# Product-key feed-forward on eight cores: routing that begins 2.25 tiles ahead of the products instead of three

## The chip, the cores and the metric

The program runs on the 8 cores of one Trainium2 chip, the same program on each with its own slice of work. The time is device microseconds of the slowest core. The engines of a core have a short name each in the profile: PE is TensorE (matmuls; PEld its weight loads), DVE is VectorE, ACT is ScalarE, POOL is GpSimd, SP is SyncE, which here only issues transfers.

## The reference

The program is a chain of six blocks. Two of them, the first and the third, are the product-key feed-forward that this case is about; the others (a gated recurrent block, two mixtures of experts, an attention) are untouched.

```python
def _L0_ffn_ref(inputs, gamma, beta, w_q, keys, key_in, key_out):
    ...
    q = (xn @ w_q.T).reshape(b, n, 2, h, kd).transpose(2, 0, 1, 3, 4)
    sim = jnp.einsum('pbnhd,hkpd->pbnhk', q, keys)
    s, i = jax.lax.top_k(sim, k)
    ...
    all_scores = (sx[..., :, None] + sy[..., None, :]).reshape(b, n, h, k * k)
    all_idx = (ix[..., :, None] * nk + iy[..., None, :]).reshape(b, n, h, k * k)
    scores, pk = jax.lax.top_k(all_scores, k)
    idx = jnp.take_along_axis(all_idx, pk, axis=-1)
    w_down = key_in[idx]
    w_up = key_out[idx]
    o = jnp.einsum('bnd,bnhkd->bnhk', inputs, w_down)
    o = jax.nn.gelu(o, approximate=False) * jax.nn.softmax(scores, axis=-1)
    return jnp.einsum('bnhk,bnhkd->bnd', o, w_up)

x = x + 0.5 * _L0_ffn_ref(_layernorm(x, axis=-1), ...)
x = x + _L0_attn_ref(_layernorm(x, axis=-1), ...)
x = x + 0.5 * _L0_ffn_ref(_layernorm(x, axis=-1), ...)
...
```

There are 8 heads, 64 sub-keys in each of two halves, 4096 experts of width 256, and the best 8 of each head are used. The kernel gathers nothing: it multiplies each token with all 4096 keys and weighs the products with a matrix A, which is zero outside the chosen experts.

## The kernel before

`peer_ffn` is called twice. The call `peer0` handles all 32 tiles of 128 tokens, `peer1` only 16. Each has a part a, which normalizes and folds weights, and a part b, which is the loop over tiles (tiles of the program named `peer0b_...` and `peer1b_...`). The diff touches part b and two lines around it.

In part b every engine runs its own instruction queue, and the order in each is written out by hand: a function `step(t, ...)` is laid down for t from -LEAD to NT-1, and within it there are 8 slots, g = 0 to 7, one for each group of 512 experts. I write (t, g) for slot g of step t. Steps below zero only fill the pipeline. The work of a tile is this.

- **Similarities** (PE, L661 and L663): two halves of 512 columns each into `psS`; ACT copies each into `sim` (L773).
- **Picks** (DVE, L823 to L886): `picks(u, g)` finds the best 8 of each half and head (L823), their indices (L827), all 64 sums (L829), the best 8 of them (L834), exponents for ACT (L837), their places (L840), and from these, by comparing and masking (L843 to L862), the two coordinates and the weight of each choice, `cat` (L867 to L886). ACT converts the indices, `topf` (L752, L753), and takes the exponential, `ex` (L766), for which it loads its table for exp and then, for the next gelu, the other one.
- **Turn** (PE, L672): `cat` is transposed into `psS`; ACT spreads it into `catT` (L744).
- **Factors** (DVE, L806, L808, L811, L813): two one-hot factors, `left` and `right`, in two halves of 64 tokens with four instructions each.
- **Build** (PE, L647): four pieces of A from the factors through the one buffer `psA`, each copied out by ACT (L761, A_ready).
- **Experts** (PE, L606): 24 matmuls in each slot, into one of three banks of `psO`; ACT takes the gelu (L733); DVE multiplies by A, the **product** (L788); ACT copies the high half (L712); the low half is made either by DVE (`low`, L892, for the slots in VEC_LOWS) or by a subtraction on PE (L616) and a copy on ACT (L717).
- **Combine** (PE, L631): 12 matmuls per slot, three slots behind; DVE adds the result to x (`add_x`, L899) and takes row statistics (L904).

In peer0 only, 16 pieces of the output keys are also split into two halves during the filling steps, by SP (load), ACT (L705, L706) and POOL (L555); `SPLITS` says at which slots. Where a DVE instruction reads what the one just ahead of it wrote, the code puts `dve.drain()` between them, which lets the writer finish first. It is not among the instructions that the listings here show.

Before the first product, (0, 0), DVE has run the picks of tiles 0, 1 and 2 whole, both halves of the factors of tile 0 and the first half of tile 1's.

## Time and profile before

| | us |
|---|---|
| time before, median of 3 runs (range) | 2619.97 (2558.93 to 2685.69) |
| profiled execution, its own time | 2559.06 |
| its span, slowest core (core 1) | 2557.1 |
| spans of the eight cores | 2546.3 to 2557.1 |

A span goes from a core's first to its last instruction; the profiled execution took 1.96 us more than its longest span. In the timelines a row gives the start, the duration, engine, line and operation, what is written and read, and in brackets how long the engine was idle before it and what ended that. Durations overlap by a little where an engine starts one instruction ahead of the end of the last; the distance between two starts is what an instruction costs in a full queue. On PE the ends are modelled.

### The profile page before, as it was taken

The numbers are of one execution on the slowest core, as the hardware profiler recorded it, in microseconds if no ns is written. First come the engines' busy times: TensorE is split into PE (matmuls) and PEld (weight loads), VectorE is DVE, ScalarE is ACT, GpSimd is POOL, SyncE is SP. The second block draws the span as 40 slices with busy tenths as digits, with TensorE's granted clock in tenths as the row PEclk, the third lists the DMA queues.
The fourth block names the chain that finished last, engine by engine and source line by source line (L and its number), as shares of the span: only waits on it lengthen the run. The fifth ranks groups of instructions, "written<-read, shape, count | busy, mean of one in ns | idle before, by whom it ended". The sixth has DMA issues, their size and how long they took to land. (4 is left out here: it accounts for less than half of the span.)

```text
span 2557.1 us, 76098 instructions; the slowest of 8 cores (2546.3 to 2557.1 us)
## 1 busy us (share of the span) xinstructions
PE 2268.0 (89%) x31292; PEld 1652.3 (65%) x31292; DVE 2170.2 (85%) x6855; ACT 1499.5 (59%) x2452; POOL 209.2 (8%) x192
## 2 busy tenths in 40 slices
PE   4489999999999999967999874899999989769996
PEld 3168888888888888944666551788888864422223
DVE  7799999999999999559898857999999747669965
ACT  3566667777767767655666542677777640127771
POOL 2300000000000000012343420000000000010000
PEclk8589999999999999988999975999999989869998
DMA  8401000000000000010000043000000010021101
GB/s 224 124 38 73 7 7 7 9 7 7 7 7 7 7 7 5 3 58 1 1 1 1 1 112 105 5 7 9 7 7 5 3 35 1 27 81 40 40 17 48
DMA packets 64186, 73.71 MB, mean 29 GB/s; under 512 B 31264, under 2 KB 55904, under 8 KB 62560
## 3 DMA queue, kind: packets, MB, share of 16 engines
q1 hardware_dynamic: 63840, 68.85, 9.2%
q8 instruction: 247, 4.05, 0.6%
q14 instruction: 99, 0.81, 0.1%
HBM read 49.65 MB, written 19.19 MB: 27 GB/s over the span
## 5 line engine op out<-in xcount | busy, mean ns | idle before, releaser
L606 PE MATMUL peer0b_psO<-peer_yTp,peer_keyin 128*128 128x128 f16 x6144 | 386.3, 220 | 2.1 <-DVE peer0b_GP L892 2.1
L606 PEld LDWEIGHTS peer0b_psO<-peer_yTp,peer_keyin 128*128 128x128 f16 x6144 | 365.9, 98 | 31.6 <-DVE peer0b_GP L892 3.1
L631 PE MATMUL peer0b_psX<-peer_keyout,peer0b_GP 128*128 128x256 f16 x3072 | 378.1, 273 | 0.0
L631 PEld LDWEIGHTS peer0b_psX<-peer_keyout,peer0b_GP 128*128 128x128 f16 x3072 | 285.1, 98 | 33.1
L733 ACT ACTIVATE peer0b_G<-peer0b_psO 128x512 f32<-128x512 f32 x256 | 152.8, 597 | 183.1 <-PE peer0b_psO L606 181.9
L788 DVE TENSOR_TENSOR peer0b_psO<-peer0b_G,peer0b_A 128x512 f32<-128x512 f32 x256 | 177.0, 692 | 32.3 <-ACT peer0b_G L733 32.3
L606 PE MATMUL peer1b_psO<-peer_yTp,peer_keyin 128*128 128x128 f16 x3072 | 193.8, 220 | 2.2 <-DVE peer1b_GP L892 2.2
L712 ACT ACTIVATE peer0b_GP<-peer0b_psO 128x512 f16<-128x512 f32 x256 | 152.0, 594 | 74.2 <-DVE peer0b_psO L788 73.3
L606 PEld LDWEIGHTS peer1b_psO<-peer_yTp,peer_keyin 128*128 128x128 f16 x3072 | 183.5, 98 | 16.5 <-DVE peer1b_GP L892 3.2
L631 PE MATMUL peer1b_psX<-peer_keyout,peer1b_GP 128*128 128x256 f16 x1536 | 188.9, 273 | 0.0
L2233 ACT ACTIVATE attb_pt<-attb_psE 128x512 f32<-128x512 f32 x256 | 139.1, 602 | 79.5 <-PE attb_psE L2177 79.1
L2272 DVE TENSOR_REDUCE attb_mx<-attb_psA 128x1 f32<-128x512 f32 x256 | 158.2, 679 | 22.7 <-PE attb_psA L2166 20.0
L631 PEld LDWEIGHTS peer1b_psX<-peer_keyout,peer1b_GP 128*128 128x128 f16 x1536 | 142.7, 98 | 16.6
L806 DVE TENSOR_TENSOR peer0b_left<-peer0b_iota,peer0b_catT 128x4096 f16<-128x4096 f16 x64 | 146.1, 2283 | 0.0
L761 ACT ACTIVATE peer0b_A<-peer0b_psA 128x1024 f32<-128x1024 f32 x128 | 139.4, 1089 | 9.8 <-PE peer0b_psA L647 8.6
L733 ACT ACTIVATE peer1b_G<-peer1b_psO 128x512 f32<-128x512 f32 x128 | 76.4, 597 | 96.0 <-PE peer1b_psO L606 95.4
L647 PE MATMUL peer0b_psA<-peer0b_right,peer0b_left 64*128 64x32 f16 x8192 | 123.8, 174 | 4.8 <-DVE peer0b_right L813 3.6
L2166 PE MATMUL attb_psA<-attb_ka,attb_qa 96*128 96x512 bf16 x256 | 105.5, 419 | 25.3 <-DMA attb_ka<-k_scratch 18.3
L647 PEld LDWEIGHTS peer0b_psA<-peer0b_right,peer0b_left 64*128 64x128 f16 x8192 | 111.1, 93 | 19.3 <-DVE peer0b_right L813 4.5
L661 PE MATMUL peer0b_psS<-peer_wcp,peer_yTp 128*128 128x512 f16 x384 | 103.2, 409 | 22.9 <-ACT peer0b_catT L744 9.6
L1115 PE MATMUL moe_psY<-moe_ewp,moe_yTp 128*128 128x512 f16 x480 | 112.4, 390 | 5.1 <-DVE all_x L1244 5.1
L788 DVE TENSOR_TENSOR peer1b_psO<-peer1b_G,peer1b_A 128x512 f32<-128x512 f32 x128 | 88.7, 693 | 32.3 <-ACT peer1b_G L733 32.3
(444 smaller groups left out, 4527.8 us busy)
## 6 DMA issues: line engine op xcount, KB each, us to landing
peer_yTp<-yT_scratch SPq DMA_DIRECT2D x48, 128.0 KB, 2.5
all_x<-in_x SPq DMA_DIRECT2D x4, 1024.0 KB, 12.2
peer0a_raw<-in_key_inT SPq DMA_DIRECT2D x16, 256.0 KB, 4.3
yT_scratch<-peer0a_yTh SPq DMA_DIRECT2D x16, 256.0 KB, 4.7
peer0b_G<-in_key_out SPq DMA_DIRECT2D x16, 256.0 KB, 3.5
keys_scratch<-peer_keyin SPq DMA_DIRECT2D x2, 2048.0 KB, 8.3
keys_scratch<-peer_keyout SPq DMA_DIRECT2D x2, 2048.0 KB, 8.1
peer_keyin<-keys_scratch SPq DMA_DIRECT2D x2, 2048.0 KB, 14.3
```

Source lines behind the costliest of these rows:

```text
L606: mm = pe.matmul(bank(t, g)[:, j * P:(j + 1) * P], keyin[:, kp, at:at + P], yTp[:, t % RT, yp, h, :], start=(j == 0 and h == 0 and n == 0) ...
L631: mm = pe.matmul(psX[:, k, 0:D], GP[:, g % RING, gp, j * P:(j + 1) * P], keyout[:, kp, jj * D:(jj + 1) * D], start=(jj == 0 and n == 0), s ...
L647: mm = pe.matmul(psA[:, s, n * NJ:(n + 1) * NJ], left[rows, h, m, :], right[rows, h, part, m, :], start=(part == 0), stop=(part == 1))
L712: act.activation(GP[:, g % RING, 0, :], bank(t, g), ACT.Copy).then_inc(high_ready, 1)
L733: act.activation(G[:, g % RING, :], bank(t, g), ACT.Gelu, scale=1 / KS).then_inc(gelu_done, 1)
L761: act.activation(dst, src, ACT.Copy, scale=PS / WS).then_inc(A_ready, 1)
L788: dve.tensor_tensor(bank(t, g), G[:, g % RING, :], A[:, k, g * JG:(g + 1) * JG, :].rearrange("p j n -> p (j n)"), ALU.mult).then_inc(prod_ ...
L806: dve.tensor_tensor(cells(left[:, h]), count(P), row(0, P), ALU.is_equal)
L1115: mm = pe.matmul(psY[:, u % 2, a, :], yTp[:, k, yp, 2 * tp + a, h, :], ewp[:, wp, h, ep * 2 * D:(ep + 1) * 2 * D], start=(h == 0 and q == ...
L2166: pe.matmul(psA[:, slot, :], qa[0:ROWS, v % RQ, st * P:(st + 1) * P], ka[0:ROWS, v % RQ, kb * 512:(kb + 1) * 512], start=True, stop=True). ...
L2233: act.activation(pt[:, (ST * n + t) % RP, kb, :], psE[:, at % 3, :], ACT.Exp, scale=SCALE).then_inc(exp_ready, 1)
L2272: dve.tensor_reduce(mx[:, t, kb:kb + 1], psA[:, i % SLOTS, :], AX_X, ALU.max).then_inc(slot_read, 1)
```

## The change

LEAD goes from 4 to 3, so there are three filling steps instead of four. The ring of inputs keeps its length of 5 (`RT = LEAD + 2`). The picks of a tile are cut into the same eight stages at other borders. Stages 0 and 1 (best 8, their indices) of tile t+3 stay in step t, at slots 6 and 7; stages 2 to 7 of tile t+2 take slots 0 to 5. Both halves of the factors of tile t+1 now stand in slots 0 to 5 of step t. Turn moves from slot 1 to slot 7; the four builds from slots 1, 3, 5, 7 to slots 4, 5, 7, 7, the last one behind everything else of the slot; the similarities, their copies, the exponential, `catT` and `topf` shift with them. The DVE makes the low halves of slots 0, 2, 3, 5 instead of 1, 2, 4, 5. The splits of peer0's keys go to other slots, nine of them to (-3, 7).

There are two more drains in a tile's picks: one ahead of the sums of stage 2, one ahead of the multiplication of stage 5.

```diff
-    LEAD = 4
+    LEAD = 3
...
-        RT = LEAD + 1
+        RT = LEAD + 2
...
-            SPLITS = {(-LEAD, NG - 1): 4, (1 - LEAD, 0): 2, (1 - LEAD, 1): 2, (1 - LEAD, 2): 2,
-                      (2 - LEAD, 0): 3, (2 - LEAD, 1): 3}
+            SPLITS = {(-LEAD, NG - 1): 9, (1 - LEAD, 4): 3, (2 - LEAD, 1): 2, (2 - LEAD, 2): 2}
...
-            VEC_LOWS = (1, 2, 4, 5)
+            VEC_LOWS = (0, 2, 3, 5)
...
-                            if g == 1 and has(t + 2):
+                            if g == 7 and has(t + 2):
                                 turn(t + 2)
-                            if g % 2 == 1 and has(t + 1):
-                                build(t + 1, g // 2)
+                            if g in (4, 5, 7) and has(t + 1):
+                                build(t + 1, (4, 5, 7).index(g))
...
-                            if g in (3, 5) and has(t + LEAD):
-                                similarities(t + LEAD, g // 5)
+                            if g in (2, 4) and has(t + LEAD):
+                                similarities(t + LEAD, g // 4)
                             if has(before(t, g, 1)[0]) and before(t, g, 1)[1] in LOWS:
                                 subtract(*before(t, g, 1))
+                            if g == 7 and has(t + 1):
+                                build(t + 1, 3)
...
+                        elif stage == 2:
+                            dve.drain()
                             dve.tensor_tensor(pair, top[:, 0:H, :].unsqueeze(3).broadcast_to([P, H, K, K]),
...
-                        elif g == 5:
+                        elif stage == 5:
                             dve.wait_ge(topf_ready, u + 1)
+                            dve.drain()
...
-                            if g < 3 and has(t + 1):
-                                factors(t + 1, 1, g, 1 - k)
-                            if 4 <= g < 7 and has(t + 2):
-                                factors(t + 2, 0, g - 4, k)
-                            if g == LAG + 2 and (has(t - 1) or has(t + 3)):
+                            if g == 0 and has(t + 2):
+                                picks(t + 2, 2)
+                            if g < 6 and has(t + 1):
+                                factors(t + 1, g // 3, g % 3, 1 - k)
+                                if g % 3 == 2:
+                                    factors(t + 1, g // 3, 3, 1 - k)
+                            if g == LAG + 2 and has(t - 1):
                                 dve.drain()
-                                if has(t - 1):
-                                    row_stats(t - 1)
-                            if has(t + 3):
-                                picks(t + 3, g)
+                                row_stats(t - 1)
+                            if 0 < g < 6 and has(t + 2):
+                                picks(t + 2, g + 2)
+                            if g >= 6 and has(t + 3):
+                                picks(t + 3, g - 6)
```

The DVE queue in the loop of peer0, from the end of one tile's picks over the first product of the next step (the first row with L788 below). Before:

```order
L886 TENSOR_TENSOR peer0b_cat<-peer0b_wt,peer0b_cat 128x128
L788 TENSOR_TENSOR peer0b_psO<-peer0b_G,peer0b_A 128x512
L806 TENSOR_TENSOR peer0b_left<-peer0b_iota,peer0b_catT 128x4096
L823 MAX peer0b_top<-peer0b_sim 128x8 x16
L788 TENSOR_TENSOR peer0b_psO<-peer0b_G,peer0b_A 128x512
L808 TENSOR_TENSOR peer0b_spot<-peer0b_iota,peer0b_catT 128x1024
L827 MAX_INDEX peer0b_topi<-peer0b_top,peer0b_sim 128x8 x16
L829 TENSOR_TENSOR peer0b_pairs<-peer0b_top 128x512
```

After, the same stretch; its lines are numbered by the new file (L893 is L886, L793 L788, L899 L892, L828 L823, L832 L827, L836 L829, L811 L806):

```order
L893 TENSOR_TENSOR peer0b_cat<-peer0b_wt,peer0b_cat 128x128
L793 TENSOR_TENSOR peer0b_psO<-peer0b_G,peer0b_A 128x512
L899 TENSOR_TENSOR peer0b_GP<-peer0b_psO,peer0b_GP 128x512
L828 MAX peer0b_top<-peer0b_sim 128x8 x16
L793 TENSOR_TENSOR peer0b_psO<-peer0b_G,peer0b_A 128x512
L832 MAX_INDEX peer0b_topi<-peer0b_top,peer0b_sim 128x8 x16
L793 TENSOR_TENSOR peer0b_psO<-peer0b_G,peer0b_A 128x512
L836 TENSOR_TENSOR peer0b_pairs<-peer0b_top 128x512
L840 MAX peer0b_best<-peer0b_pairs 128x8 x8
L842 TENSOR_TENSOR peer0b_expo<-peer0b_best 128x64
L811 TENSOR_TENSOR peer0b_left<-peer0b_iota,peer0b_catT 128x4096
```

What moved: `cat` used to be complete right ahead of the product of slot 0; now it is complete ahead of that of slot 6, and two products, a low half, the best-8 search and the index search lie between it and the product of slot 0.

The PE queue around the end of a step. Before, from the experts of slot 7 over those of the next slots 0 and 1 to the turn (L672) and the first build (L647):

```order
L606 MATMUL peer0b_psO<-peer_yTp,peer_keyin 128x128 x24
L647 MATMUL peer0b_psA<-peer0b_right,peer0b_left 128x32 x64
L631 MATMUL peer0b_psX<-peer_keyout,peer0b_GP 128x256 x12
L616 MATMUL peer0b_psO<-peer0b_GP,peer0b_neg_ident 128x512
L606 MATMUL peer0b_psO<-peer_yTp,peer_keyin 128x128 x24
L631 MATMUL peer0b_psX<-peer_keyout,peer0b_GP 128x256 x12
L616 MATMUL peer0b_psO<-peer0b_GP,peer0b_neg_ident 128x512
L606 MATMUL peer0b_psO<-peer_yTp,peer_keyin 128x128 x24
L672 MATMUL peer0b_psS<-all_ident,peer0b_cat 128x128 x4
L647 MATMUL peer0b_psA<-peer0b_right,peer0b_left 128x32 x64
```

After, from the experts of slot 7 (L605) to those of the next slot 0:

```order
L605 MATMUL peer0b_psO<-peer_yTp,peer_keyin 128x128 x24
L671 MATMUL peer0b_psS<-all_ident,peer0b_cat 128x128 x4
L646 MATMUL peer0b_psA<-peer0b_right,peer0b_left 128x32 x64
L630 MATMUL peer0b_psX<-peer_keyout,peer0b_GP 128x256 x12
L615 MATMUL peer0b_psO<-peer0b_GP,peer0b_neg_ident 128x512
L646 MATMUL peer0b_psA<-peer0b_right,peer0b_left 128x32 x64
L605 MATMUL peer0b_psO<-peer_yTp,peer_keyin 128x128 x24
```

What moved: the turn and the last two builds of A now stand between the experts of slot 7 and those of slot 0, whose product needs the whole of A.

## Rows read from the trace of the kernel before

**Rows 1.** The page's first part: busy time (share of the span), instructions.

```profile
PE 2268.0 (89%) x31292; PEld 1652.3 (65%) x31292; DVE 2170.2 (85%) x6855; ACT 1499.5 (59%) x2452; POOL 209.2 (8%) x192
```

**Rows 2.** Window of peer0's loop: length, DVE busy, clock, DMA share, GB/s.

```profile
400.00:1000.00 600.00, 575.84 (x2207) 1.00 0.03 7
```

**Rows 3.** Waits in 400 to 1000 us, DVE's longest: total us, times, longest.

```profile
DVE peer0b_right L811 <- issue: 0.4, 1, 0.4
```

**Rows 4.** Timeline of DVE, one step of peer0's loop.

```profile
402.21 0.69 DVE L788 TENSOR_TENSOR peer0b_psO<-peer0b_G,peer0b_A 128x512 f32<-128x512 f32 x1
402.81 0.68 DVE L892 TENSOR_TENSOR peer0b_GP<-peer0b_psO,peer0b_GP 128x512 f16<-128x512 f32 x1
...
409.46 0.40 DVE L899 SCALAR_TENSOR_TENSOR all_x<-peer0b_psX,all_x 128x256 f32<-128x256 f32 x1
...
410.38 2.28 DVE L806 TENSOR_TENSOR peer0b_left<-peer0b_iota,peer0b_catT 128x4096 f16<-128x4096 f16 x1
412.74 0.18 DVE L843 TENSOR_SCALAR peer0b_rank<-peer0b_pick 128x64 uint16<-128x64 uint16 x1
...
414.89 0.68 DVE L808 TENSOR_TENSOR peer0b_spot<-peer0b_iota,peer0b_catT 128x1024 f16<-128x1024 f16 x1
...
439.74 0.40 DVE L899 SCALAR_TENSOR_TENSOR all_x<-peer0b_psX,all_x 128x256 f32<-128x256 f32 x1
```

**Rows 5.** Timeline of DVE, filling steps of peer1 and its first product.

```profile
1561.03 0.67 DVE L829 TENSOR_TENSOR peer1b_pairs<-peer1b_top 128x512 f32<-128x512 f32 x1
...
1569.80 2.12 DVE L823 MAX8 peer1b_top<-peer1b_sim 128x8 f32<-128x64 f32 x16
1575.11 0.67 DVE L829 TENSOR_TENSOR peer1b_pairs<-peer1b_top 128x512 f32<-128x512 f32 x1
...
1610.60 0.69 DVE L788 TENSOR_TENSOR peer1b_psO<-peer1b_G,peer1b_A 128x512 f32<-128x512 f32 x1
```

**Rows 6.** Timeline of PE, peer1: a build and 48 expert matmuls at half clock.

```profile
1611.29 1.04 PE L647 MATMUL peer1b_psA<-peer1b_right,peer1b_left 64*128 64x32 f16 x64
...
1612.66 4.55 PE L606 MATMUL peer1b_psO<-peer_yTp,peer_keyin 128*128 128x128 f16 x48
```

**Rows 7.** Timeline of ACT, filling steps of peer0: key splits.

```profile
88.44 0.62 ACT L705 ACTIVATE peer_keyout<-peer0b_G 128x512 f16<-128x512 f32 x1
...
99.81 0.61 ACT L706 ACTIVATE peer0b_G<-peer0b_G 128x512 f32<-128x512 f32 x1
```

**Rows 8.** Timeline of DVE, peer0: best-8 search of tile 1, first product.

```profile
107.70 2.12 DVE L823 MAX8 peer0b_top<-peer0b_sim 128x8 f32<-128x64 f32 x16
...
149.49 0.69 DVE L788 TENSOR_TENSOR peer0b_psO<-peer0b_G,peer0b_A 128x512 f32<-128x512 f32 x1
```

**Rows 9.** Timeline of PE and ACT around a turn and a build, peer0's loop.

```profile
424.22 0.39 PE L672 MATMUL peer0b_psS<-all_ident,peer0b_cat 128*128 128x128 f16 x4
424.54 0.97 PE L647 MATMUL peer0b_psA<-peer0b_right,peer0b_left 64*128 64x32 f16 x64
425.44 1.48 PE L631 MATMUL peer0b_psX<-peer_keyout,peer0b_GP 128*128 128x256 f16 x12
425.54 1.02 ACT L761 ACTIVATE peer0b_A<-peer0b_psA 128x1024 f32<-128x1024 f32 x1
...
426.76 0.38 PE L616 MATMUL peer0b_psO<-peer0b_GP,peer0b_neg_ident 128*128 128x512 f16 x1
426.97 1.50 PE L606 MATMUL peer0b_psO<-peer_yTp,peer_keyin 128*128 128x128 f16 x24
```

**Rows 10.** Timeline, end of peer0's loop: DVE at (29, 0), PE build of (29, 7), last add.

```profile
1029.18 0.69 DVE L788 TENSOR_TENSOR peer0b_psO<-peer0b_G,peer0b_A 128x512 f32<-128x512 f32 x1
...
1049.48 0.96 PE L647 MATMUL peer0b_psA<-peer0b_right,peer0b_left 64*128 64x32 f16 x64
...
1105.31 0.42 DVE L899 SCALAR_TENSOR_TENSOR all_x<-peer0b_psX,all_x 128x256 f32<-128x256 f32 x1 [5.04 <-PE peer0b_psX L631]
```

**Rows 11.** Window, end of peer0's loop: PE, PEld, DVE, ACT, POOL busy.

```profile
1038.95:1064.72 25.77, 25.77 (x547) 23.45 (x545) 16.83 (x23) 14.74 (x25) 0.00 (x0) 1.00 0.01 3
```

More of the change, by code:

```diff
@@ L736, in step @@
                                 high(*before(t, g, 1))
-                            if g == 2 and has(t + 2):
-                                v = t + 2
+                            if g == 0 and has(t + 1):
+                                v = t + 1
                                 act.wait_ge(cat_turned, v + 1)
@@ L747, in step @@
                                 ins.then_inc(catT_ready, 1)
-                            if g == 3 and has(t + 3):
-                                act.wait_ge(sim_used, t + 4)
+                            if g == 1 and has(t + 2):
+                                act.wait_ge(sim_used, t + 3)
                                 turned = topf[:].rearrange("p k r -> p r k")
@@ L814, in factors, with picks @@
                                               ).then_inc(factors_ready, 1)
-                    def picks(u, g):
-                        if g == 0:
+                    def picks(u, stage):
+                        if stage == 0:
                             for r in range(2 * H):
@@ L823, in picks @@
                                 dve.max(top[:, r, :], sim[:, r * NK:(r + 1) * NK])
-                        elif g == 1:
+                        elif stage == 1:
                             dve.drain()
@@ L852, in picks @@
                             dve.tensor_tensor(hv, hv, of, ALU.mult)
-                        elif g == 6:
+                        elif stage == 6:
                             for width in (K // 2, K // 4):
@@ L910, in step @@
                                 add_x(t - 1, 1 - k)
-                            if g == 3 and has(t + 1):
-                                factors(t + 1, 1, 3, 1 - k)
-                            if g == 7 and has(t + 2):
-                                factors(t + 2, 0, 3, k)
                             if has(t):
```

36 lines of the change are left out of this document (19 added, 17 removed).

## The prediction

> **What bounds the kernel now.** I read the page's busy shares first: PE 89% and DVE 85% of the span, ACT far behind [rows 1]. Shares do not say which of the two sets the pace, so next came the windows of the product-key loop. In 600 us of peer0 the DVE is busy for 575.84 [rows 2]. Then the waits of the same stretch: the DVE's longest is 0.4 us, once, put down to issue [rows 3]. So all its idle time is the small gap at a drain, and the DVE never waits for anybody; its queue is the bound of the loop. From one `add_x` to the next, that is one step, it takes 439.74 - 409.46 = 30.28 us [rows 4]. PE keeps close behind and has little to spare.
>
> At the two ends it is different. Before the first product the DVE works alone through picks and factors; the first product comes at 149.49 in peer0 [rows 8] and at 1610.60 in peer1 [rows 5]. After the last picks PE is the bound: in a step of 25.77 us it is busy throughout while the DVE has only 16.83 us of work [rows 11]. So the change is to be read in three places: filling, loop, end.
>
> I cost a DVE instruction by the distance of starts. The product at 402.21 lasts 0.69 but the next one starts 0.60 later [rows 4]: 0.09 of overlap. `left` started at 410.38 and lasted 2.28, and the instruction behind the drain starts at 412.74, 0.08 after its end [rows 4]. A drain so costs 0.09 + 0.08 = 0.17 us.
>
> **Filling: a gain.** Two pieces of DVE work go from before the first product to behind it. Stages 2 to 7 of one tile's picks: the same stages of tile 0 of peer1 run alone from 1561.03 to 1569.80, 8.77 us [rows 5]. Half a tile's factors: `left` 2.28 - 0.09 = 2.19, `spot` 0.68 and its two like, each less 0.09, plus a drain of 0.17 [rows 4]: 4.15 by the rounded costs. Together 12.9 us.
>
> Peer1: the DVE would be free for the first product at 1610.60 - 12.9 + 2 x 0.34 (two extra drains in each of two tiles) = 1598.4. But now `cat` of tile 1 is complete only 5.31 us before that (the best-8 and index searches of tile 2, 1569.80 to 1575.11 [rows 5]), and behind it on PE stand the turn (about 0.65 to the end of its issue at half clock), a build of 1.04, a copy of 1.02 on ACT, a build of 1.04 (PE may not write `psA` before the copy) and then the 24 expert matmuls of (0, 0), half of 4.55 = 2.3 [rows 6, 9]; a gelu of 0.6 and hand-overs of some 0.3 follow: 6.95 us. The product therefore waits for PE and ACT, not for the DVE: 1598.4 - 5.3 + 6.95 = 1600.0, a gain of 10.6.
>
> Peer0: nine key pieces now stand together on ACT, ahead of `topf` and `ex` of tile 0 and of the first similarity copy of tile 1. Nine pieces took from 88.44 to 99.81 + 0.61 = 100.4, a similarity copy among them; they were paced by loads and POOL [rows 7]. Started at 92.4, behind the second similarity copy of tile 0, they end at 104.4; `topf` (0.7), table and exponential (1.6) and the copy (0.5) end at 107.2, PE needs 3.4 for the second half at half clock, and the copy is there at 111.2. The DVE's last eight searches then end at 112.2, against 107.70 + 2.1 = 109.8 [rows 8]: 2.4 late. First product: 149.49 - 12.9 + 2.4 + 0.34 (tile 0's drains lie in the wait) + 1.64 (the same chain as in peer1) = 141.0, a gain of 8.5. The transfer of `yTp` for tile 3, no longer loaded in part a, stands behind the key loads on SP and lands some 30 us before step 0 wants it: nothing. Sum of the filling: -19.1 us, between -5 (all taken by ACT and PE at half clock) and -25.8 (all of 12.9, twice).
>
> **Loop: a loss.** Same instructions, two more drains per tile: 2 x 0.17 = 0.34 us. The step is DVE-bound from 0 to 28 in peer0 and 0 to 12 in peer1: 42 x 0.34 = +14.3. Its cover: none, since the DVE is the bound.
>
> Does the new order make the DVE wait? The tightest place is the product of slot 0. With `cat` complete at time 0, the DVE has the product of slot 6 and a low half (1.2), the two searches (5.31) and the product of slot 7 (0.6): it arrives at 7.1. On the other side: turn to build 0.06 + 0.32, build 0.97, copy from 1.4 to 2.4; PE meanwhile the combine (1.32) and the subtraction (0.21), to 2.8; last build to 3.8; copy to 4.9; a low half (0.5) and the gelu (0.6) on ACT, 6.0 [rows 9]. The experts of slot 0 end at 5.2, ahead of the gelu. So 1.1 us are left, and the DVE does not wait. Queued behind the turn's new wait on PE are both builds and everything of the next slot; I take PE to stand there for about 1.5 us per step, which is its spare time, now gathered in one place. At slots 1 and 3 the similar sums leave 1 us and more.
>
> **End: part of the gain goes back.** The picks of the last tile now end six slots later, at (29, 5). Up to there the DVE has, from (29, 0): six products and three low halves, 9 x 0.60; two halves of factors, 2 x 4.15; the picks, 8.77 + 0.34; `add_x` 0.3 and statistics 0.5: 23.6 us. Then PE, which stands at the turn of (29, 7): turn and one build, 1.28, and after that what it does in the kernel before from 1049.48, where the experts of (29, 7) are through, to the last add at 1105.31 [rows 10]: 55.8. That makes 23.6 + 1.3 + 55.8 = 80.7 after (29, 0), against 1105.31 - 1029.18 = 76.1 [rows 10]. Loss 4.6 per call, +9.2; bounds +2 and +16 (PE lead at the turn one slot more or less, 2.7 us, and its stalls).
>
> **Sum.** -19.1 + 14.3 + 9.2 = +4.4 us on the profiled execution's 2559.06: **2563.5 us**. That execution agrees with the lowest of the three runs shown (2558.93); their median is 2619.97, and I forecast a run like the profiled one.
>
> **A rule that speaks otherwise.** The rows above show a product starting 0.60 us after one that lasts 0.69, and 0.08 of gap behind a drain [rows 4]. The Trainium skill, "VectorE: DVE Perf Modes", section "The DRAIN you can't avoid", says that a flush follows every DVE operation and "the next op does not start until the 8-stage pipe empties". By that rule an explicit drain finds an empty pipe and costs nothing, the loop term is 0 and the sum 2549; the overlap in the rows speaks against it.
>
> **The rivals.**
> 1. *Drains are free*, because what is paid at the two new places is saved elsewhere: the new order puts different neighbours together, and I have no row for these two drains. For it: each drain's cost is known only from other pairs. Against: the 0.09 and 0.08 hold wherever I looked. The step stays 30.28; 2563.5 - 14.3 = 2549.
> 2. *A new wait at the product of slot 0* (the slower side). Turn, build, copy, build, copy, gelu is a chain through three engines that starts only when `cat` is done, where it used to have a step and more. It decides from 1.1 us beyond the 6.0 worked out. For it: six hand-overs, ACT also has the high half of slot 6 in between, and each tenth counts 42 times. Against: the sum above. At 2 us beyond, the DVE waits 0.9 per step: +38, 2601; at 1.5 beyond, 2580. Slower by over 2% (51 us) needs 2.3 us beyond.
> 3. *The head start is not had*: ACT's nine pieces and PE at half clock eat it, filling -5 instead of -19: 2578.
> 4. *The end costs nothing more and the filling gives all*: -25.8 + 14.3 + 4 = 2551.5.
>
> **Chances.** Forecast, within 8 us of 2563.5: 0.5. Rival 1 0.17, rival 4 0.08, rival 3 0.1, rival 2 0.15, of which 0.04 beyond 2%. Within 2% is about what a measurement of this kernel can tell from no change. The range runs from rival 1 with a good filling, 2545, to rival 2 at somewhat under 1 us per step, 2592. Faster by over 2% needs more than all the DVE work that is moved: 0.01; slower 0.04; same 0.95.
>
> **What would show it.** First product near 141 in peer0, and 10 to 11 us earlier after part a in peer1. Steps of 30.62 from `add_x` to `add_x` (30.28: rival 1; 31 and more with DVE waits at slot 0 on ACT's gelu or on A: rival 2). The interval between the `add_x` of steps 28 and 29 near 30, since the DVE then still has picks, where that of the kernel before is shorter than a step. PE waits at the turn on `cat`, 1 to 2 us per step. Wrong it would be if the DVE waits anywhere in the loop, or if the granted clock falls below 1.00 there.

## The result, and the profile after

The changed kernel takes 2577.06 us (median of 6 runs, 2573.92 to 2674.29). Against the kernel before, the ratio is **1.0067, 95% interval 1.0047 to 1.0087**: 12 to 22 us slower, which is under 2%. The program has a second, slower state of lower clock on some cores; runs in it are left out of every ratio here and below, and where too few others remained no ratio is given. I had forecast +4.4 us (1.0017), which lies outside the interval. The direction was right, and so was what bounds the loop. The size was not: all three terms were off, the price of the drains, the filling of peer0 and the end.

A whole span is a noisy measure here: between the two loops and behind them run blocks that the change does not touch, and the stretch between the loops took 436.5 to 443.7 us on the cores of the one trace and 438.7 to 448.5 on those of the other. So in all that follows I also use the **loop sum**: in each call the time from the first similarity matmul to the last `add_x`, both calls added, median of the eight cores. Before it is 1551.1 us, after it is 1567.0: +15.9.

| us, median of the cores | before | after | change | forecast |
|---|---|---|---|---|
| filling, peer0 / peer1 | 64.2 / 61.6 | 60.0 / 50.4 | -4.2 / -11.2 | -8.5 / -10.6 |
| product of slot 0 of step 0 to that of step 29 / 13, both calls (42 steps) | 1273.3 | 1292.7 | +19.4 | +14.3 |
| from there to the last `add_x`, peer0 / peer1 | 76.1 / 76.1 | 81.8 / 82.5 | +5.6 / +6.4 | +4.6 / +4.6 |
| 27 + 11 full steps, `add_x` to `add_x` | 1152.7 | 1170.7 | +17.9 | |
| last four intervals, peer0 / peer1 | 89.6 / 89.6 | 96.7 / 97.4 | +7.1 / +7.8 | |
| first product to first `add_x`, both | 93.6 | 92.0 | -1.5 | |
| first product to end, both | 1425.5 | 1456.9 | +31.3 | +23.5 (14.3 + 9.2) |

(Sums of medians differ from medians of sums by some tenths. The rows with a forecast are cut as the prediction cuts them. An interval goes from one `add_x` to the next. The last four intervals begin half a step before the product of step 29 or 13 and hold 1.5 us a call that the new order of the slots moves there.)

The page's first part, against [rows 1]:

```profile
PE 2261.8 (88%) x31292; PEld 1653.1 (64%) x31292; DVE 2186.4 (85%) x6855; ACT 1498.9 (58%) x2456; POOL 211.7 (8%) x192
```

The window of [rows 2]:

```profile
400.00:1000.00 600.00, 571.33 (x2161) 1.00 0.03 7
```

The waits of the same 600 us, against [rows 3]:

```profile
PE peer0b_psS L671 <- DVE peer0b_cat L893: 23.3, 19, 1.6
...
DVE peer0b_right L816 <- issue: 0.4, 1, 0.4
DVE peer0b_pairs L864 <- issue: 0.4, 1, 0.4
DVE peer0b_upper L869 <- issue: 0.4, 1, 0.4
DVE peer0b_pairs L859 <- issue: 0.4, 1, 0.4
```

DVE still waits for nobody. In the 600 us it gets through fewer instructions (2161 for 2207), since each step takes longer. Shared out over steps of 30.28 and 30.73 us, the windows give 29.1 us busy and 1.2 idle before, 29.3 and 1.5 after. A drain does both: it takes away the overlap of two neighbours, which then counts as busy time, and it leaves a small gap. PE now stands 1.2 us a step at the turn, for `cat` (23.3 us in 19 waits). The step itself, DVE on core 1, against [rows 4]:

```profile
531.43 0.42 DVE L906 SCALAR_TENSOR_TENSOR all_x<-peer0b_psX,all_x 128x256 f32<-128x256 f32 x1
531.76 0.69 DVE L793 TENSOR_TENSOR peer0b_psO<-peer0b_G,peer0b_A 128x512 f32<-128x512 f32 x1
532.36 0.68 DVE L899 TENSOR_TENSOR peer0b_GP<-peer0b_psO,peer0b_GP 128x512 f16<-128x512 f32 x1
...
546.37 0.68 DVE L793 TENSOR_TENSOR peer0b_psO<-peer0b_G,peer0b_A 128x512 f32<-128x512 f32 x1
547.14 0.69 DVE L836 TENSOR_TENSOR peer0b_pairs<-peer0b_top 128x512 f32<-128x512 f32 x1
...
562.16 0.42 DVE L906 SCALAR_TENSOR_TENSOR all_x<-peer0b_psX,all_x 128x256 f32<-128x256 f32 x1
```

A step is 30.73 us, 0.45 more than before (forecast 0.34). The product at 531.76 has no drain behind it and the next starts 0.60 later; the one at 546.37 has the new drain behind it, and the sums start 0.77 later: 0.17 for the drain. The second new drain stands between a `left` and the multiplication of stage 5. They start 2.36 apart, where a `left` without a drain behind it takes 2.20: 0.16.

The first products, timeline of DVE, against [rows 5] and [rows 8]:

```profile
147.07 0.70 DVE L793 TENSOR_TENSOR peer0b_psO<-peer0b_G,peer0b_A 128x512 f32<-128x512 f32 x1 [3.25 <-ACT peer0b_G L742]
...
1618.78 0.70 DVE L793 TENSOR_TENSOR peer1b_psO<-peer1b_G,peer1b_A 128x512 f32<-128x512 f32 x1 [1.44 <-ACT peer1b_G L742]
```

In peer1 the product waits 1.44 us for the PE and ACT chain (forecast 1.64). In peer0 it waits 3.25, and comes at 147.07 instead of near 141 (1.3 us of that lie ahead of the call: its first similarities start at 86.1 on this core, not at 84.8). Most of the difference is ACT's table load for the gelu. In peer0 it starts when PE has ended the experts of slot 0 (1.70 us idle); in peer1 it ran while PE was still at them:

```profile
145.14 1.28 ACT L742 ACT_TABLE_LOAD   x1 [1.70 <-PE peer0b_psO L605]
...
1616.80 1.28 ACT L742 ACT_TABLE_LOAD   x1
```

From the end of these experts to the start of the gelu it is 1.38 us in peer0 and 0.04 in peer1. Peer0's queue has one wait more ahead of this gelu, for the key pieces; whether that is what holds the load back was not tested.

The end of peer0's loop, where [rows 10] and [rows 11] were. First PE, then DVE, then windows (length; busy of PE, PEld, DVE, ACT, POOL; PE's clock):

```profile
1063.58 0.40 PE L671 MATMUL peer0b_psS<-all_ident,peer0b_cat 128*128 128x128 f16 x4 [1.85 <-DVE peer0b_cat L893]
1063.91 0.99 PE L646 MATMUL peer0b_psA<-peer0b_right,peer0b_left 64*128 64x32 f16 x64
1064.83 2.74 PE L630 MATMUL peer0b_psX<-peer_keyout,peer0b_GP 128*128 128x256 f16 x12
1067.36 0.63 PE L615 MATMUL peer0b_psO<-peer0b_GP,peer0b_neg_ident 128*128 128x512 f16 x1
...
1068.84 1.51 PE L605 MATMUL peer0b_psO<-peer_yTp,peer_keyin 128*128 128x128 f16 x24
```

```profile
1071.01 0.70 DVE L793 TENSOR_TENSOR peer0b_psO<-peer0b_G,peer0b_A 128x512 f32<-128x512 f32 x1 [5.68 <-ACT peer0b_G L742]
```

```profile
1060.00:1064.00 4.00, 2.15 (x40) 1.85 (x38) 3.69 (x12) 1.10 (x2) 0.00 (x0) 1.00 0.00 0
1064.00:1068.00 4.00, 4.00 (x81) 2.65 (x81) 1.33 (x3) 1.62 (x2) 0.00 (x0) 0.57 0.01 4
1068.00:1072.00 4.00, 4.00 (x106) 3.59 (x107) 0.70 (x1) 3.06 (x5) 0.00 (x0) 1.00 0.02 4
```

PE is busy for 2.15 of 4 us, waits 1.85 for the last tile's `cat`, and then the granted clock is at 0.57 for 4 us, for the most part its lower level, 1.2 of 2.4 GHz: the combine takes 2.74 where one at full clock takes 1.48 [rows 9]. In the loop DVE has the next picks to do meanwhile; at the last turn it has nothing, and sits idle for 5.68 us.

Not every core loses the clock there. PE waited 1.85 or 1.86 us at this turn on all eight; the clock then fell on four of them in peer0 and on seven in peer1. On core 2 in peer0 it did not:

```profile
1062.14 0.40 PE L671 MATMUL peer0b_psS<-all_ident,peer0b_cat 128*128 128x128 f16 x4 [1.86 <-DVE peer0b_cat L893]
...
1063.37 1.48 PE L630 MATMUL peer0b_psX<-peer_keyout,peer0b_GP 128*128 128x256 f16 x12
```

From the turn to the last `add_x` it is 57.2 us on that core and 58.7 on core 1.

### The profile page after: what moved, and what is told of

The parts are those of the page before. It is cut to its first block and busy times, and to the rows that moved or that the text cites. A ratio compares the mean times of both kernels' runs of the same rounds, so it can differ in the third digit from the quotient of the medians.

```text
span 2580.4 us, 76188 instructions; the slowest of 8 cores (2563.4 to 2580.4 us)
## 1 busy us (share of the span) xinstructions
PE 2261.8 (88%) x31292; PEld 1653.1 (64%) x31292; DVE 2186.4 (85%) x6855; ACT 1498.9 (58%) x2456; POOL 211.7 (8%) x192
## 5 line engine op out<-in xcount | busy, mean ns | idle before, releaser
L605 PE MATMUL peer0b_psO<-peer_yTp,peer_keyin 128*128 128x128 f16 x6144 | 387.9, 220 | 0.0
L605 PEld LDWEIGHTS peer0b_psO<-peer_yTp,peer_keyin 128*128 128x128 f16 x6144 | 364.8, 98 | 22.4 <-issue 0.3
L793 DVE TENSOR_TENSOR peer0b_psO<-peer0b_G,peer0b_A 128x512 f32<-128x512 f32 x256 | 177.2, 692 | 27.6 <-ACT peer0b_G L742 27.6
L605 PE MATMUL peer1b_psO<-peer_yTp,peer_keyin 128*128 128x128 f16 x3072 | 194.2, 220 | 0.0
L605 PEld LDWEIGHTS peer1b_psO<-peer_yTp,peer_keyin 128*128 128x128 f16 x3072 | 182.7, 99 | 10.9 <-issue 0.2
L2278 DVE TENSOR_REDUCE attb_mx<-attb_psA 128x1 f32<-128x512 f32 x256 | 158.2, 681 | 22.2 <-PE attb_psA L2172 19.5
L726 ACT ACTIVATE peer0b_A<-peer0b_psA 128x1024 f32<-128x1024 f32 x128 | 130.8, 1022 | 69.0 <-PE peer0b_psA L646 68.8
L811 DVE TENSOR_TENSOR peer0b_left<-peer0b_iota,peer0b_catT 128x4096 f16<-128x4096 f16 x64 | 147.1, 2299 | 1.7 <-ACT peer0b_catT L753 1.7
L2172 PE MATMUL attb_psA<-attb_ka,attb_qa 96*128 96x512 bf16 x256 | 105.5, 419 | 24.5 <-DMA attb_ka<-k_scratch 17.9
L1562 PE MATMUL mix_psR<-mix_h1p,mix_wip 128*128 128x512 f16 x480 | 108.7, 388 | 6.3 <-POOL mix_h1p L1477 3.4
```

The costliest lines, as they stand in the source:

```text
L605: mm = pe.matmul(bank(t, g)[:, j * P:(j + 1) * P], keyin[:, kp, at:at + P], yTp[:, t % RT, yp, h, :], start=(j == 0 and h == 0 and n == 0) ...
L726: act.activation(dst, src, ACT.Copy, scale=PS / WS).then_inc(A_ready, 1)
L793: dve.tensor_tensor(bank(t, g), G[:, g % RING, :], A[:, k, g * JG:(g + 1) * JG, :].rearrange("p j n -> p (j n)"), ALU.mult).then_inc(prod_ ...
L811: dve.tensor_tensor(cells(left[:, h]), count(P), row(0, P), ALU.is_equal)
L1562: mm = pe.matmul(psR[:, at % PR, :], wip[:, wpart, hh, m * P:(m + 1) * P], h1p[:, hpart, hh, :], start=(hh == 0 and e == 0), stop=(hh == D ...
L2278: dve.tensor_reduce(mx[:, t, kb:kb + 1], psA[:, i % SLOTS, :], AX_X, ALU.max).then_inc(slot_read, 1)
```

## The experiments

Theory 1: DVE sets the loop, and what a step lost is the two drains. Rival A: drains are free and the new order, with PE's wait at the turn, costs it. Then two questions on the ends: why peer0's filling gained half of what was forecast (theory: GpSimd's pieces of keys slow DVE; rival D: the pieces' own chain), and why the end cost more (theory: PE's last turn). The table has every run: the step (median from `add_x` to `add_x`, peer0), filling and end (here the last four intervals) of both calls, the loop sum, and the ratio to the kernel before, run beside it.

| run | step | filling 0 / 1 | end 0 / 1 | loop sum | ratio (95%) |
|---|---|---|---|---|---|
| before | 30.28 | 64.2 / 61.6 | 89.6 / 89.6 | 1551.1 | 1 |
| after | 30.73 | 60.0 / 50.4 | 96.7 / 97.4 | 1567.0 | 1.0067 (1.0047 to 1.0087) |
| two_drains_fewer | 30.34 | 59.7 / 50.4 | 96.6 / 97.0 | 1547.9 | 1.0024 (0.9989 to 1.0060) |
| before_two_drains_more | 30.73 | 64.0 / 61.2 | 89.6 / 89.6 | 1570.8 | 1.0077 (1.0058 to 1.0096) |
| turn_after_combine | 30.73 | 57.2 / 49.1 | 95.2 / 95.6 | 1558.7 | none |
| five_drains_fewer | 29.81 | 59.3 / 49.8 | 94.5 / 94.4 | 1523.3 | 0.9871 (0.9848 to 0.9895) |
| before_three_drains_fewer | 29.76 | 63.5 / 60.2 | 89.6 / 89.6 | 1528.9 | 0.9896 (0.9808 to 0.9984) |
| pool_pieces_tiny | 30.73 | 54.5 / 50.7 | 95.8 / 96.2 | 1560.0 | none |
| pieces_moved | 30.72 | 61.2 / 48.0 | 96.2 / 97.6 | 1565.8 | none |
| drains_turn_pieces | 29.81 | 54.7 / 47.9 | 93.8 / 93.8 | 1516.0 | 0.9836 (0.9742 to 0.9930) |
| pieces_gated | 29.82 | 55.5 / 47.9 | 93.8 / 93.8 | 1516.3 | 0.9870 (0.9850 to 0.9890) |

For two_drains_fewer the row is of cores 2 to 5, since on the others PE ran slow through the first four steps of peer1.

**Two drains fewer.**

```diff
                         elif stage == 2:
-                            dve.drain()
                             dve.tensor_tensor(pair, ...)
...
                         elif stage == 2:      # of the factors
-                            dve.drain()
+                            if h == 0 or not has(u + 1):
+                                dve.drain()
```

> The changed kernel with two of VectorE's drains a tile taken out again: the one ahead of the sums of the eight best (the drain behind the eight best already lies between), and the one ahead of the second half's right factors (the drains of the tree sums, between it and the spots, cover it). Nothing else moves. Theory 1 (VectorE sets the step, and a drain costs it the 0.15 to 0.18 us that its neighbours' starts show): the step goes from 30.73 to about 30.38 us, and the kernel loses 48 tiles x 2 x 0.17 = 16 us, so it comes out within 0.1% of the kernel before (ratio 1.0005, against 1.0067 for the change). Rival A (the next operation would have waited for the pipe anyway, and the 0.45 us a step that the changed loop has gained come from the new order, as from TensorE's 1.2 us wait at the turn): step 30.7, ratio still about 1.0065.

The same place as above in the changed kernel, DVE on core 5:

```profile
523.71 0.42 DVE L906 SCALAR_TENSOR_TENSOR all_x<-peer0b_psX,all_x 128x256 f32<-128x256 f32 x1
...
538.45 0.68 DVE L793 TENSOR_TENSOR peer0b_psO<-peer0b_G,peer0b_A 128x512 f32<-128x512 f32 x1
539.04 0.68 DVE L836 TENSOR_TENSOR peer0b_pairs<-peer0b_top 128x512 f32<-128x512 f32 x1
```

The sums now start 0.59 after the product, not 0.77. Of the two drains taken out, this one is new in the change; the other, ahead of a right factor, stood in both kernels, and there the starts go from 0.79 to 0.60. That is 0.37 of the 0.39 by which the step falls to 30.34. The 38 full steps take 1153.9 (before 1152.7), and the loop sum is 19.1 below the change and 3.2 below the kernel before. PE still waits at the turn (15.9 us in the same window, 20 times), in a loop that is nearly as fast as before: rival A is out. The ratio, 1.0024, agrees, but its interval is wide (0.9989 to 1.0060).

**The kernel before, two drains more.**

```diff
                                 if g - 1 in VEC_LOWS:
                                     low(t, g - 1)
+                                if g in (0, 7):
+                                    dve.drain()
```

> The kernel before, with two drains more per tile, behind VectorE's work of slots 0 and 7 (a product, written to PSUM), and nothing else changed: no shorter lead, no other order. Theory 1: 48 x 2 x 0.17 to 0.18 = 16 to 17.5 us more, step 30.28 -> 30.63, ratio 1.0065: as much as the whole change measured. Rival A (drains free, the order costs): ratio 1.000, step 30.28. Rival B (the loss of the change sits in its ends and fillings and drains count for half): about 1.003.

Step 30.73, loop sum +19.7, ratio 1.0077: two drains alone, in the old order and with the old lead, lose what the change lost in its steps. Rival A (1.000) and rival B (1.003) are out. The drain behind the product of slot 0, ahead of a `left`, cost more than the rest, DVE on core 5:

```profile
516.60 0.69 DVE L788 TENSOR_TENSOR peer0b_psO<-peer0b_G,peer0b_A 128x512 f32<-128x512 f32 x1
517.45 2.29 DVE L806 TENSOR_TENSOR peer0b_left<-peer0b_iota,peer0b_catT 128x4096 f16<-128x4096 f16 x1 [0.16 <-issue]
```

0.85 from start to start, where 0.60 is usual: 0.25 for this drain. Behind the product of slot 7 it is 0.79 for 0.60, so 0.19. The two make up 0.44 of the 0.45 of the step.

**Five drains fewer.** Beside the two above:

```diff
                         elif stage == 4:
-                            dve.drain()
+                            if not has(u - 1):
+                                dve.drain()
...
                             dve.tensor_tensor(ixy[:]..., hot[:, 0], hot[:, 1], ALU.add)
-                            dve.drain()
-                            dve.tensor_scalar(upper[:], ixy[:, 1, :], float(NJ), None, ALU.is_ge)
...
                             dve.reciprocal(inv[:], total[:])
+                            dve.tensor_scalar(upper[:], ixy[:, 1, :], float(NJ), None, ALU.is_ge)
...
-                                dve.drain()
+                                if not (has(t + 1) or has(t + 2)):
+                                    dve.drain()
                                 row_stats(t - 1)
```

The second row of `cat`, which reads `upper`, moves behind the weights, past the next drain.

> The changed kernel with five drains a tile fewer, 12 for 17: the two of the run with two fewer, the one ahead of the ranks (the one ahead of the right factors in the same slot covers it), the one ahead of the row's statistics (those of the tree cover it), and the one between the tree's last sum and the comparison that follows it, which moves behind the reciprocal, past a drain that is there anyway. Theory 1: 48 x 5 x 0.17 = 41 us less (36 to 43 by 0.15 to 0.18 each), step 29.88, ratio to the kernel before 0.991 (0.990 to 0.993). Rival A (drains free): ratio 1.0067. Rival C (TensorE, busy 0.92 of a step, or the chain from the routing to the product of slot 0, which had 1.1 us to spare, is next in line): the first two or three drains count, the rest turns into waits of VectorE, step 30.2 to 30.4, ratio near 0.998.

DVE on core 5, one step:

```profile
516.25 0.42 DVE L905 SCALAR_TENSOR_TENSOR all_x<-peer0b_psX,all_x 128x256 f32<-128x256 f32 x1
...
546.06 0.42 DVE L905 SCALAR_TENSOR_TENSOR all_x<-peer0b_psX,all_x 128x256 f32<-128x256 f32 x1
```

29.81, a little under the expected 29.88, and a loop sum 43.6 below the change (41 expected). Over the 38 full steps it is 35.5 us, 0.19 per drain. DVE's waits in 400 to 1000 us are one of 0.4 at issue; PE is busy 594.6 of the 600 us there. So rival C, a new bound that swallows part of it, did not come, but PE is now next. At the last turn PE waits 1.3 us instead of 1.85, and the clock stays at 1.00 on all eight cores in both calls.

**The kernel before, three drains fewer**: the old lead with the same 12 drains.

```diff
                         elif stage == 2:      # of the factors
-                            dve.drain()
+                            if h == 1 and not has(u + 2) or h == 0 and not (has(u - 3) or has(u + 1)):
+                                dve.drain()
```

and `upper` moved as above.

> The kernel before (lead of three tiles, its order) with three drains a tile fewer, 12 for 15, as many as the run with five fewer of the changed kernel has: the two ahead of the right factors, covered by drains of the same or the slot before, and the one between the tree's last sum and the comparison. Theory 1 (0.184 us a drain in the step, as five fewer showed, 30.73 -> 29.81): step 29.73, loops 48 x 3 x 0.19 = 27 us shorter, ratio 0.989. The shorter lead itself is then the difference to the run with five fewer: by the fillings (-15) and ends (+10) of the first runs that one should be faster by about 4 us, so 0.987 there against 0.989 here. Rival E (the shorter lead is a loss by itself, drains apart): this run is faster than the one with five fewer.

The loop sum falls by 22.2 us where 27 were expected: the three drains taken out here were worth 0.17 each in a step. It is 1528.9 against 1523.3 with the shorter lead: **at an equal number of drains the new order with its shorter lead gains 5.5 us** (by cores 1525.7 to 1531.0 against 1519.9 to 1524.1). The step is even 0.05 longer with it, the fillings are 14.6 shorter and the ends 9.7 longer. Rival E is out by the loop sums; the two ratios alone could not tell it. The lead was not changed without the order, so what each does alone is not shown.

**Turn behind the combine.**

```diff
-                            if g == 7 and has(t + 2):
-                                turn(t + 2)
...
                                 subtract(*before(t, g, 1))
+                            if g == 7 and has(t + 2):
+                                turn(t + 2)
                             if g == 7 and has(t + 1):
                                 build(t + 1, 3)
```

> The changed kernel with TensorE's turn of tile t+2 in slot 7 moved behind the third build, the combine and the subtract of that slot, so that TensorE no longer stands 1.2 to 1.8 us a step waiting for the routing's last write. Theory 1 (VectorE sets the loop, so TensorE's wait costs nothing in it, but does in the last turn of each call, where VectorE then sat idle 5.68 us and the combine ran at half clock): step unchanged at 30.73, each call's end shorter by the 1.85 us of waiting and up to 1.5 us of half clock, so 3 to 7 us less in all, ratio 1.004 to 1.0055. Rival A (the wait at the turn is what the loop lost): step 30.3, 20 us less, ratio 0.999. Against both: the copy of the turned picks comes later and VectorE waits for it ahead of the left factors of slot 0, which would show as a wait at that line and a slower loop.

The last turn of peer0, PE on core 5, and the product behind it:

```profile
1056.12 1.48 PE L630 MATMUL peer0b_psX<-peer_keyout,peer0b_GP 128*128 128x256 f16 x12
1057.59 0.39 PE L615 MATMUL peer0b_psO<-peer0b_GP,peer0b_neg_ident 128*128 128x512 f16 x1
1057.82 0.39 PE L671 MATMUL peer0b_psS<-all_ident,peer0b_cat 128*128 128x128 f16 x4
```

```profile
1061.67 0.70 DVE L793 TENSOR_TENSOR peer0b_psO<-peer0b_G,peer0b_A 128x512 f32<-128x512 f32 x1 [3.57 <-ACT peer0b_G L742]
```

No wait, no half clock on any core, 3.57 us idle for 5.68. The ends get 1.5 and 1.8 us shorter, and the fillings 2.8 and 1.3, which I had not expected: in the filling a build of tile 0, too, stood behind the turn of tile 1. The wait of the first product falls from 3.25 to 1.00 in peer0 and from 1.44 to nothing in peer1. Loop sum -8.2. The step stays 30.73 although PE's wait at the turn is gone from the loop, which speaks against rival A again.

**GpSimd's pieces made small.** This kernel leaves out most of the low part of the output keys: GpSimd computes 16 columns of each piece's 512, the rest is zero.

```diff
-                                pool.tensor_tensor(piece_of(keyout, 1, i), G[:, i % RING, :], piece_of(keyout, 0, i),
+                                pool.tensor_tensor(piece_of(keyout, 1, i)[:, 0:16], G[:, i % RING, 0:16],
+                                                   piece_of(keyout, 0, i)[:, 0:16],
```

> The changed kernel in which GpSimd computes 16 of the 512 columns of each of the 16 pieces of the output keys' low part, so that its 1.13 us of work per piece shrinks to little; the rest of that low part is set to zero ahead of the pieces, so this part of the computation is left out. ScalarE's two passes over each piece, the loads and every order stay. Theory 1 (the filling of the first call gained 4.2 us where 8.5 were forecast, since GpSimd's pieces lie over VectorE's tensor operations of the picks and slow them: sums 1.62 us for 0.69, one-hot 1.49 for 0.69, weights 1.27 and 1.02 for 0.28 and 0.23, left factor 3.25 for 2.28): these rows go back to their lengths in the second call and the first product comes 4 to 6 us earlier after the first similarities (60.0 -> 55 or so). Rival D (ScalarE's 18 passes of the pieces ahead of the copy of the picks set it, 1.5 us of wait, and the DMA): the rows above shrink or not, but the first product moves under 2 us.

In the changed kernel, GpSimd and then DVE on core 1:

```profile
94.91 4.49 POOL L554 TENSOR_TENSOR peer_keyout<-peer0b_G,peer_keyout 128x512 f16<-128x512 f32 x4 [7.63 <-ACT peer0b_G L707]
...
105.35 2.30 POOL L554 TENSOR_TENSOR peer_keyout<-peer0b_G,peer_keyout 128x512 f16<-128x512 f32 x2 [0.37 <-ACT peer0b_G L707]
110.11 3.43 POOL L554 TENSOR_TENSOR peer_keyout<-peer0b_G,peer_keyout 128x512 f16<-128x512 f32 x3 [2.46 <-ACT peer0b_G L707]
```

```profile
98.33 1.62 DVE L836 TENSOR_TENSOR peer0b_pairs<-peer0b_top 128x512 f32<-128x512 f32 x1
...
107.05 1.16 DVE L859 TENSOR_TENSOR peer0b_pairs<-peer0b_pairs,peer0b_topf 128x1024 f16<-128x1024 f16 x1 [1.51 <-ACT peer0b_topf L762]
...
111.49 1.02 DVE L886 SCALAR_TENSOR_TENSOR peer0b_wt<-peer0b_ex,peer0b_inv 128x64 f32<-128x64 f32 x1
```

The same three with small pieces, DVE on core 5:

```profile
92.85 0.69 DVE L840 TENSOR_TENSOR peer0b_pairs<-peer0b_top 128x512 f32<-128x512 f32 x1
...
99.53 0.69 DVE L863 TENSOR_TENSOR peer0b_pairs<-peer0b_pairs,peer0b_topf 128x1024 f16<-128x1024 f16 x1 [1.76 <-ACT peer0b_topf L766]
...
102.54 0.22 DVE L890 SCALAR_TENSOR_TENSOR peer0b_wt<-peer0b_ex,peer0b_inv 128x64 f32<-128x64 f32 x1
```

Each DVE operation that met a piece lasted up to 1 us longer, and no longer does. What such operations last beyond their usual time adds up to 7.0 us in the changed kernel's filling (median of the cores), to nothing here, and to 2.5 us in the kernel before, whose pieces stood elsewhere. The first product comes 5.5 us earlier (60.0 to 54.5), so rival D (under 2 us) is out. Two waits stay: 1.76 for `topf` behind ACT's nine pieces, and 3.25 for the gelu behind its table load. So GpSimd's work over DVE's is the larger cause of the miss in the filling, and the table load the other.

**Pieces moved, and pieces gated.** Two attempts to use that.

```diff
-            SPLITS = {(-LEAD, NG - 1): 9, (1 - LEAD, 4): 3, (2 - LEAD, 1): 2, (2 - LEAD, 2): 2}
+            SPLITS = {(-LEAD, 5): 2, (-LEAD, NG - 1): 4, (1 - LEAD, NG - 1): 5, (2 - LEAD, NG - 1): 5}
```

> The changed kernel with the 16 pieces of the output keys placed otherwise in the filling: 2 ahead of the first tile's second copy of similarities, 4 behind it, 5 each in slot 7 of the next two steps, where VectorE runs the maxima and their indices, instead of 9, 3, 2, 2. Theory 1 (GpSimd's pieces slow VectorE's tensor operations but not its maxima and index searches, whose rows have one length with and without them; the copy of the picks stands behind the nine pieces): the wait of 1.51 us for the copied picks goes, most of the lengthened rows too, and the first product comes 3 to 5 us earlier, all else equal: 60.0 -> 56, the whole 0.1 to 0.2% below the change. Rival D (the pieces wait for their loads wherever they stand): the filling stays within 1.5 us, or grows where the copies of similarities now wait for a load.

It failed: 61.2 for 60.0. ACT reaches slot 7 before DVE has finished its slot 5, so five pieces began over the routing's last writes, GpSimd, then DVE on core 1, with the first product last:

```profile
105.72 4.49 POOL L554 TENSOR_TENSOR peer_keyout<-peer0b_G,peer_keyout 128x512 f16<-128x512 f32 x4 [7.84 <-ACT peer0b_G L707]
```

```profile
105.74 1.22 DVE L886 SCALAR_TENSOR_TENSOR peer0b_wt<-peer0b_ex,peer0b_inv 128x64 f32<-128x64 f32 x1
106.88 2.30 DVE L886 SCALAR_TENSOR_TENSOR peer0b_cat<-peer0b_ex,peer0b_inv 128x64 f16<-128x64 f32 x2
109.26 1.10 DVE L893 TENSOR_TENSOR peer0b_cat<-peer0b_wt,peer0b_cat 128x128 f16<-128x128 f32 x1
110.28 2.11 DVE L828 MAX8 peer0b_top<-peer0b_sim 128x8 f32<-128x64 f32 x16
...
146.91 0.70 DVE L793 TENSOR_TENSOR peer0b_psO<-peer0b_G,peer0b_A 128x512 f32<-128x512 f32 x1 [4.96 <-ACT peer0b_G L742]
```

The lengthening adds up to 8.1 us instead of 7.0. The wait for `topf` is gone, but the first product now waits 4.96 for ACT instead of 3.25.

**All three** (five drains, the turn, the pieces as moved):

> The changed kernel with all three: five drains fewer, the turn behind the combine, the pieces moved. Theory 1: the parts act at different places and add up, 43.8 us (loops of five fewer) + 8 (fillings and ends of the turn) + 3 to 5 (pieces) = 55 us below the change in the loops, step 29.81, ratio to the kernel before about 0.983 (0.981 to 0.986). Rival C (with the step at 29.8 TensorE or the chain from the turn is next): the step stays above 29.9 and VectorE shows waits in the loop, ratio 0.986 or more.

Loop sum 1516.0, 51.0 below the change and 35.1 below the kernel before (55 expected below the change; drains and turn alone gave 43.6 and 8.2, the pieces nothing more); the step 29.81, so rival C is out again. It has the shortest loop sum of all, though by only 0.3 us, and a ratio of 0.9836, whose interval (0.9742 to 0.9930) leaves open whether it is faster by 2%. Its spans are 2511.6 to 2520.4 us on the eight cores, against 2546.3 to 2557.1 before.

The same with the pieces held by a wait until `cat` of the first and of the second tile is written:

```diff
+            SPLITS = {(-LEAD, 5): 3, (-LEAD, NG - 1): 3, (2 - LEAD, 0): 5, (2 - LEAD, 4): 3, (2 - LEAD, NG - 1): 2}
...
+                        if t == 2 - LEAD and g in (0, NG - 1) and SPLIT_KEYS:
+                            act.wait_ge(cat_ready, 1 + g // 7)
```

> The run with drains, turn and pieces again, the 16 pieces placed by what VectorE does at the time: 3 behind the first copy of similarities and 3 behind the second (VectorE waits or runs maxima), 5 held until the first tile's routing is written (VectorE then runs the next tile's maxima and index searches), 3 over the left factor and an index search, 2 held until the second tile's routing is written. In the run with the pieces merely moved they had begun one or two operations too early, over the routing's last writes (1.22, 2.30 and 1.10 us for 0.23, 0.35 and 0.29). Theory 1 (GpSimd's work lengthens VectorE's tensor operations, not its maxima and index searches): first product 2 to 4 us earlier in the first call, 54.7 -> 51 to 53 us, all else as it was, the loops' sum 1516.4 -> 1513 or so. Rival D (the length of the pieces' own chain, load, ScalarE, GpSimd, sets the filling): no gain, or the copy of the turned picks, now 5 pieces later, makes VectorE wait at its left factor.

55.5 for 54.7: no gain. The rule held, DVE on core 4 with four pieces at 105.60 to 110.09:

```profile
104.25 2.12 DVE L831 MAX8 peer0b_top<-peer0b_sim 128x8 f32<-128x64 f32 x16
...
109.57 1.07 DVE L838 TENSOR_TENSOR peer0b_pairs<-peer0b_top 128x512 f32<-128x512 f32 x1
112.69 2.29 DVE L813 TENSOR_TENSOR peer0b_left<-peer0b_iota,peer0b_catT 128x4096 f16<-128x4096 f16 x1 [0.56 <-ACT peer0b_catT L755]
```

The maxima and the index searches behind them keep their lengths under GpSimd's work, the sums do not. The lengthening falls from 5.5 to 3.6 us (medians of the cores). But `catT`, now behind five pieces, came 0.56 late, the first product waits 3.6 us for ACT instead of 2.2, and the three pieces meant for an index search slipped onto the right factors and the ranks behind them. Neither of the two places tried for these 18 us of GpSimd's work made the filling shorter.

## Why the prediction was off, point by point

- **DVE sets the loop and does not wait in it**: right, before and after, and with five drains fewer too.
- **"2 x 0.17 = 0.34 us" a step, "+14.3"**: the first term that failed; it was 0.45 a step and 19.4 us over the 42 steps. The two new drains do cost 0.17 and 0.16 by their neighbours' starts. What the term left out is that the price depends on the neighbours: 0.15 to 0.19 at most places, 0.25 at one, and between their new neighbours several of the old drains cost 0.01 to 0.02 more each (ahead of a right factor 0.19, before 0.18). Per drain an ordinary step changed by 0.20 us (two taken out), 0.23 (two put in), 0.18 (five taken out) and 0.17 (three taken out of the kernel before). With as many drains as before, but the new order, a step is 30.34 for 30.28. The pauses told of below are the rest: beyond 38 ordinary steps the full steps hold 2.1 us before and 3.0 after (4.4 with two drains more, 0.9 with two fewer).
- **The Trainium skill**, "VectorE: DVE Perf Modes", section "The DRAIN you can't avoid": read as the prediction reads it, the explicit drains would be free (2549 us). The traces decide against that in four kernels, at 0.17 to 0.23 us per drain in an ordinary step. The same section goes on: "A next op that is not held starts earlier", and the rows agree with that part: without a drain the next start comes 0.60 us behind an operation of 0.69. Rival 1, which held that drains are free, is out.
- **Rival 2, a wait at the product of slot 0**: did not come; the slack worked out was there. PE's wait at the turn came as forecast (1.2 us a step for 1.5) and cost nothing in the loop.
- **Filling, peer1**: right (-11.2 for -10.6), with its wait of 1.44 for 1.64.
- **Filling, peer0, "a gain of 8.5"**: failed, it was 4.2. Two costs were put at nothing. GpSimd's part of each piece lies over DVE's tensor operations and lengthens them, by 7.0 us where it was 2.5 before. And "the same chain as in peer1" has ACT's table load of 1.28 us in it in peer0: the product waits 3.25 for 1.64. Together that is more than the miss of 4.3; the 2.4 us of lateness that I had priced for ACT's nine pieces were too many (DVE waits 1.51 on core 1), and some of the lengthening lies under other waits. The Trainium skill has the rule for the first, "SBUF — State Buffer", section "Who interferes with whom": a VectorE instruction with two inputs in SBUF contends with a GpSimd instruction that reads it, and the later one waits. The rows agree: sums 1.62 for 0.69 over a piece of 1.12, maxima unchanged.
- **End, "Loss 4.6 per call"**: failed by less, it was 5.6 and 6.4. DVE's part was right: the last turn starts 23.7 and 24.1 us behind the product of (29, 0) and (13, 0), for 23.6. From there to the end the sum had 57.1 at full clock. On the two calls of single cores where nothing disturbed PE (core 2 in peer0, core 5 in peer1) it is 57.2; the medians are 58.0 and 58.4, and 58.4 to 58.7 where the granted clock fell. So what was put at nothing is the clock after PE's wait, up to 1.5 us a call. The turn moved behind the combine, which takes wait and half clock away, leaves a loss of 4.2 and 4.5. That the interval from step 28 to step 29 would stay near 30 came true (30.7, before 23.3).
- **Sum**: 42 steps and end +31.3 for +23.5, filling -15.4 for -19.1; +15.9 for +4.4. All three errors had the same sign. The bounds given for filling and end held; the drain's price had none. The range, 2545 to 2592, holds the measured median. Rival 3's 2578 lies closest to it, but by accident: its filling of -5 did not come, and neither did the -25.8 of rival 4.

Not settled: why a drain costs 0.15 between one pair of neighbours and 0.25 between another, and what sets the pauses.

## What to carry to other kernels

In a loop where one engine never waits, count what lies between its instructions too: look for drains that another drain already covers, and let independent chains share one; here that was worth 44 us, and the shorter lead with its order, at an equal number of drains, 5.5. A shorter lead pays only its filling less its end, so price the last turn as carefully as the first product. And where GpSimd works beside VectorE, ask which of VectorE's operations lie under it, not only whether an engine is free.

## What the runs showed of the hardware

- A drain costs VectorE 0.17 to 0.23 us of an ordinary step, the mean over two, three or five drains a tile, and 0.15 to 0.25 by the starts of its neighbours.
- VectorE pauses for 0.35 to 0.45 us "at issue", at fixed steps: in the changed kernel steps 17, 18, 19, 21 and 22 of peer0 and three of peer1 take 31.0 to 31.1 us instead of 30.73, on all eight cores alike. The kernel before has four such steps and three with about half of that; with two drains fewer there are three, with two more in the kernel before twelve. From one such step to the next the pause stands a few instructions earlier in the queue (L869, L864, L859 in steps 17 to 19). I did not find what sets the place.
- At the end of a call PE waited 1.85 us for the last `cat` and was busy for 2.15 of 4 us. On 11 of 16 occasions (eight cores, two calls) the granted clock then fell to its lower level for about 3.5 us, 0.57 over 4 us on core 1; on the others it stayed at 1.00. After a wait of 1.3 us there (five drains fewer), and in the loop, with a wait of up to 1.6 us at every turn, it stayed at 1.00.
- A GpSimd operation of 1.12 us adds up to 1 us to a VectorE tensor operation with two inputs that it meets, and nothing to the maxima and index searches. The one-input shift `rank` is lengthened too (1.13 for 0.18 in pieces_gated, L852).
